# Bias rows spread on chip, a deferred x load and a new order of ScalarE in the start of a modulated feed-forward kernel

**Profiler page.** How to read it: one execution, slowest core, us unless ns; L and a number is a source line. 1 busy time by engine, 2 the same in 40 slices (tenths; PEclk the granted TensorE clock), 3 DMA queues, 4 the chain that set the end, 5 groups by cost and what they waited for, 6 DMA issues and landing times.

```text
span 1160.3 us, 19273 instructions
## 1 busy us (share of the span) xinstructions
PE 1152.3 (99%) x7003; PEld 947.8 (82%) x7003; DVE 581.1 (50%) x1401; ACT 210.7 (18%) x426; POOL 172.6 (15%) x158
## 2 busy tenths in 40 slices
PE   7999999999999999999999999999999999999999
PEld 6778888888888888888888888888888888888887
DVE  5545555445555455554455554455544556544541
ACT  4831111110111111111111111101111111111010
POOL 3311011110111110111100111101111101111010
DMA  9931211211211112112112121122121121121200
GB/s 335 390 109 55 76 56 56 74 50 61 75 56 56 56 54 75 63 50 75 55 56 75 56 56 66 45 75 70 53 65 56 54 75 56 56 72 50 65 37 37
DMA packets 50560, 88.55 MB, mean 76 GB/s; under 512 B 4945, under 2 KB 9201, under 8 KB 50417
## 3 DMA queue, kind: packets, MB, share of 16 engines
q1 hardware_dynamic: 50352, 88.26, 22.3%
q10 hardware_dynamic: 192, 0.08, 0.0%
HBM read 54.75 MB, written 33.57 MB: 76 GB/s over the span
## 4 chain that ended last, share of the span: by engine, by line
PE 97%; ACT 2%; DVE 0%; issue 0%; POOL 0%; ACTq 0%; POOLq 0%
PE main L533 80%; PE ring L424 10%; PE small L435 3%; PE ring L460 2%; ACT signs L304 2%; PE ring L469 1%; PE small L442 1%; PE main L477 0%; PE ring L566 0%; ACT halves L310 0%; PE small L446 0%; ACT L350 0%; PE ring L493 0%; DVE halves L607 0%; ACT exps L322 0%
## 5 line engine op out<-in xcount | busy, mean ns | idle before, releaser
L533 PE MATMUL main<-signs,halves 128*128 128x512 f32 x4096 | 961.7, 393 | 2.2 <-ACT signs L304 1.1
L533 PEld LDWEIGHTS main<-signs,halves 128*128 128x128 f32 x4096 | 760.0, 188 | 162.7 <-ACT signs L304 4.7
L270 POOL TENSOR_TENSOR xs<-xs,bias_rows 128x512 f32<-128x512 f32 x128 | 161.0, 1287 | 923.2 <-PE ring L424 908.3
L649 DVE TENSOR_TENSOR results<-main,out_scale 128x512 f32<-128x512 f32 x128 | 88.2, 689 | 309.4 <-PE main L533 211.3
L601 DVE TENSOR_TENSOR y<-ring,bias_y 128x512 f32<-128x512 f32 x128 | 88.4, 692 | 204.0 <-PE ring L424 201.1
L424 PEld LDWEIGHTS ring<-mixed,xs 128*128 128x128 f32 x1024 | 119.7, 192 | 2.5 <-issue 0.2
L424 PE MATMUL ring<-mixed,xs 128*128 128x128 f32 x1024 | 120.2, 275 | 0.0
L310 ACT ACTIVATE halves<-y 128x512 fp32r<-128x512 f32 x128 | 79.9, 633 | 172.9 <-DVE y L612 172.9
L318 ACT ACTIVATE gate_parts<-small 128x128 f32<-128x128 f32 x32 | 8.8, 276 | 562.7 <-PE small L435 562.7
L653 DVE TENSOR_TENSOR results<-results,xs 128x512 f32<-128x512 f32 x128 | 101.3, 791 | 13.3
L607 DVE TENSOR_TENSOR halves<-y,halves 128x512 fp32r<-128x512 f32 x128 | 88.0, 688 | 13.4 <-ACT halves L310 7.3
(11 more groups left out here) (73 smaller groups left out, 158.2 us busy)
## 6 DMA issues: line engine op xcount, KB each, us to landing
xs<-in_x SPq DMA_DIRECT2D x128, 256.0 KB, 3.1
out<-results SPq DMA_DIRECT2D x128, 256.0 KB, 2.5
w_loaded<-in_ffn_wT SPq DMA_DIRECT2D x16, 1024.0 KB, 9.1
bias_y<-bias_table SPq DMA_DIRECT2D x30, 64.0 KB, 3.6
bias_rows<-in_ffn_bias SPq DMA_DIRECT2D x1, 1024.0 KB, 13.1
out_scale<-in_scales SPq DMA_DIRECT2D x1, 512.0 KB, 5.0
mix_w<-in_mixT SPq DMA_DIRECT2D x1, 512.0 KB, 5.8
mlp_in<-in_mlp SPq DMA_DIRECT2D x1, 217.0 KB, 2.5
```

The costliest lines, as they stand in the source:

```text
L270: nc.gpsimd.tensor_tensor(xs[odd][:, columns(n)], xs[odd][:, columns(n)], bias_rows[:, columns(n)], ALU.add).then_inc(x_biased, 1)
L533: done = nc.tensor.matmul(main[n % 2][:, :], halves[odd][:, k, half, :], signs[:, n, k, :], start=(m % MM == 0), stop=(m % MM == MM - 1))
L649: nc.vector.tensor_tensor(results[n % 2][:, :], main[n % 2][:, :], out_scale[:, columns(n)], ALU.mult).then_inc(scaled, 1)
```

**Starting point.**

| what | value |
|---|---|
| time, median of 3 runs | 1163.87 us (1163.21 to 1164.04) |
| profiled execution: its own time, its span | 1162.18 us, 1160.3 us |
| busy share of the span: PE, DVE, ACT, POOL | 99%, 50%, 18%, 15% |
| share of the chain that ended last: main products, signs on ScalarE | 80%, 2% |
| 24 warm-up products at 9.91 us; 32 at 20.40 us | 2.74 us; 1.95 us |
| subtraction for the first low half, ahead of the first main product at 26.22 us | 25.38 us, 0.69 us |
| GpSimd's mix for the second batch ends | 21.8 us |
| bias rows: load issued; us to landing; GpSimd's first use | 23.55 us; 13.1 us; 36.73 us |
| weight loads: issue of the last nine; median to landing | 26.02 to 53.23 us; 9.1 us |
| ScalarE's last sign ends | 63.9 us |
| DMA share of the stretch from 26.2 to 66 us | 0.94, 349 GB/s |

**Computes.**

```python
h = gelu(cond @ W0 + b0); h = gelu(h @ W1 + b1)
att = softmax(h @ W2 + b2)                             # (32, 8)
agg_w = einsum('bk,koi->boi', att, weight[..., 0])     # (32, 128, 128)
y = einsum('boi,bih->boh', agg_w, x) + (att @ bias_k)[:, :, None]
yf = y.reshape(-1, 2048)
routing = softmax(yf @ gate_w.T, axis=1)               # (4096, 8)
in_scale = routing @ in_channel_scale                  # (4096, 2048)
out_scale = routing @ out_channel_scale
ffn = yf * in_scale @ sign(ffn_weight).T * out_scale + ffn_bias
out = x + ffn.reshape(x.shape)
```

**Patch.** The bias row of 8 KB is loaded into one partition (in y, which is free then) on ScalarE's queue. Four products of a row of ones with 512 columns of it spread it over the partitions; ScalarE copies them from PSUM to `bias_rows`. They stand where 16 and 24 warm-up products stood; the other warm-up products write a bank of their own, and the last 32 become 24. The loads of the first two column blocks of x of the third batch, with a row of `bias_y`, wait for the last piece of weights. ScalarE takes its signs at other places among its other work. The first column block of the first batch takes four high halves, then four low halves. VectorE's product for `stack` comes ahead of its first y sums, and the products behind the last batch read other patterns.

```diff
@@ -16,7 +16,6 @@
 NW = 512
 PARTS = 2
 DMA = 16
-WARM_UP = 24
 W_AHEAD = 3
 
 
@@ -103,6 +102,7 @@
         bias_kept = results[1][0:B, 0:P]
         mixed_b = results[1][:, P:2 * P]
         terms = [results[1][:, 2 * P:3 * P], results[1][:, 3 * P:4 * P]]
+        bias_row = y[0:1, :, :].rearrange("p c t -> p (c t)")
         bias_table = nc.dram_tensor("bias_table", (B, P), F32, kind="Internal").ap()
         scales_in = out_scale[:, 0:2 * NW].rearrange("p (s w) -> p s w", s=2)
         scales_high = out_scale[:, 2 * NW:4 * NW].rearrange("p (s w) -> p s w", s=2)
@@ -111,7 +111,9 @@
         main = [bank(f"main{i}") for i in range(2)]
         ring = [bank(f"ring{g}") for g in range(NG)]
         small = bank("small")
+        spare = bank("spare")
         gate_sum = small[:, 0:T]
+        bias_banks = [ring[0], ring[1], main[0], main[1]]
         bias_sum = small[:, 2 * T:3 * T]
         gate_turned = small[:, 3 * T:4 * T]
         first_att = small[:, 0:E]
@@ -123,6 +125,8 @@
         gates_in = sem("gates_in")
         scales_in_done = sem("scales_in_done")
         bias_in = sem("bias_in")
+        bias_spread = sem("bias_spread")
+        bias_rows_kept = sem("bias_rows_kept")
         x_in = [[sem(f"x_in{i}_{n}") for n in range(NB)] for i in range(2)]
         w_in = [sem(f"w_in{i}") for i in range(NB * NG)]
         w_signed = sem("w_signed")
@@ -218,10 +222,9 @@
                 if u == NG:
                     for n in range(NB):
                         sp.dma_start(xs[1][:, columns(n)], x[1, :, columns(n)]).then_inc(x_in[1][n], DMA)
-                if u == NG + 2:
-                    sp.dma_start(bias_rows[:, :], ffn_bias.partition_broadcast(P)).then_inc(bias_in, DMA)
 
             def step(b, pair, odd, more, early):
+                loading = early and odd == 0
                 for n in range(NB):
 
                     sp.wait_ge(result_ready, NB * b + n + 1)
@@ -229,13 +232,19 @@
                                  results[n % 2][:, :]).then_inc(stored[n % 2], DMA)
                     if isinstance(b, int) and b + 2 >= B:
                         continue
-                    sp.dma_start(xs[odd][:, columns(n)],
-                                 x[bass.ds(b + 2, 1), :, columns(n)].rearrange("o p w -> (o p) w"))\
-                      .then_inc(x_in[odd][n], DMA)
-                    if n == 0:
-                        sp.dma_start(bias_y[odd][:, :],
-                                     bias_table[bass.ds(b + 2, 1), :].rearrange("o t -> (o t)")
-                                     .partition_broadcast(P)).then_inc(bias_y_in[odd], DMA)
+                    if loading and n == 0:
+                        continue
+                    if loading and n == 1:
+
+                        sp.wait_ge(w_in[NB * NG - 1], DMA)
+                    for i in ((0, 1) if loading and n == 1 else (n,)):
+                        sp.dma_start(xs[odd][:, columns(i)],
+                                     x[bass.ds(b + 2, 1), :, columns(i)].rearrange("o p w -> (o p) w"))\
+                          .then_inc(x_in[odd][i], DMA)
+                        if i == 0:
+                            sp.dma_start(bias_y[odd][:, :],
+                                         bias_table[bass.ds(b + 2, 1), :].rearrange("o t -> (o t)")
+                                         .partition_broadcast(P)).then_inc(bias_y_in[odd], DMA)
 
             steps(sp, step)
             for i in range(2):
@@ -282,7 +291,7 @@
                 pool.wait_ge(second_mix, 2 * k)
                 nc.gpsimd.tensor_tensor(mixed[1][:, :], mixed[1][:, :], terms[k % 2], ALU.add).then_inc(second_mix, 1)
 
-            pool.wait_ge(bias_in, DMA)
+            pool.wait_ge(bias_rows_kept, NB)
             add_bias(0, 0)
 
             def step(b, pair, odd, more, early):
@@ -337,6 +346,7 @@
                 nc.scalar.activation(out_scale[:, columns(n)], ring[n][:, :], ACT.Copy).then_inc(out_scale_ready, 1)
 
 
+            act.dma_start(bias_row, ffn_bias.unsqueeze(0)).then_inc(bias_in, DMA)
             act.wait_ge(constants, 1)
             nc.scalar.activation(warm[:, :], ones[0:1, 0:1], ACT.Gelu).then_inc(warmed, 1)
 
@@ -351,21 +361,31 @@
             act.wait_ge(att_steps, 2)
             nc.scalar.activation(exps[0:B, :], logits[:, :], ACT.Exp, bias=top[0:B, :],
                                  accum_out=total[0:B, :]).then_inc(att_exp, 1)
+            for n in range(NB):
+                act.wait_ge(bias_spread, n + 1)
+                nc.scalar.activation(bias_rows[:, columns(n)], bias_banks[n][:, :], ACT.Copy)\
+                  .then_inc(bias_rows_kept, 1)
             keep_first_bias()
+            sign_pieces(1)
             act.wait_ge(bias_table_mm, 1)
             nc.scalar.activation(bias_kept, main[1][0:B, 0:P], ACT.Copy).then_inc(bias_table_kept, 1)
             act.wait_ge(bias_table_kept, 1)
             act.dma_start(bias_table, bias_kept).then_inc(bias_table_stored, DMA)
-            sign_pieces(4)
+            sign_pieces(3)
             keep_gate_parts(0)
             route_exps(0)
+            sign_pieces(4)
             act.wait_ge(bias_table_stored, DMA)
             act.dma_start(bias_y[1][:, :], bias_table[1, :].partition_broadcast(P)).then_inc(bias_y_in[1], DMA)
+            keep_route(0, 0)
             sign_pieces(5)
-            keep_route(0, 0)
-            for g in range(NG):
-                high(g, 0, 0)
+            high(0, 0, 0)
+            high(1, 0, 0)
+            sign_pieces(6)
+            high(2, 0, 0)
             sign_pieces(7)
+            high(3, 0, 0)
+            sign_pieces(8)
             for n in range(NB):
                 keep_out_scale(0, n, first=True)
 
@@ -373,7 +393,7 @@
                 q, nxt = b + 1, 1 - odd
                 loading = early and odd == 0
                 if loading:
-                    sign_pieces(SPB + 4)
+                    sign_pieces(SPB + 6)
                 if more:
                     keep_gate_parts(q)
                 if not loading:
@@ -381,16 +401,18 @@
                         keep_out_scale(b, n)
                 if not more:
                     return
+                if loading:
+                    sign_pieces(2 * SPB)
                 route_exps(q)
                 if loading:
-                    sign_pieces(2 * SPB + 2)
+                    sign_pieces(2 * SPB + 4)
                 keep_route(q, nxt)
-                if loading:
-                    sign_pieces(2 * SPB + 5)
                 for g in range(NG):
                     if loading:
-                        sign_pieces(2 * SPB + 7 + 3 * g)
+                        sign_pieces(2 * SPB + 7 + 2 * g)
                     high(g, q, nxt)
+                if loading:
+                    sign_pieces(NB * SPB)
 
             steps(act, step)
 
@@ -404,6 +426,7 @@
             def bias_table_product():
 
                 pe.wait_ge(att_kept, 2)
+                pe.wait_ge(bias_rows_kept, NB)
                 nc.tensor.matmul(main[1][0:B, 0:P], attT[:, :], mix_b, start=True, stop=True)\
                   .then_inc(bias_table_mm, 1)
 
@@ -474,7 +497,11 @@
             def keep_warm(rounds):
                 with pe.Fori(0, rounds):
                     for _ in range(8):
-                        nc.tensor.matmul(main[0][:, 0:P], unit[:, :], unit[:, :], start=True, stop=True)
+                        nc.tensor.matmul(spare[:, 0:P], unit[:, :], unit[:, :], start=True, stop=True)
+
+            def spread_bias(n):
+                nc.tensor.matmul(bias_banks[n][:, :], ones[0:1, :], bias_row[:, columns(n)], start=True, stop=True)\
+                  .then_inc(bias_spread, 1)
 
             pe.wait_ge(constants, 7)
             keep_warm(2)
@@ -484,7 +511,8 @@
             nc.tensor.matmul(ring[1][:, 0:B], w1, h1[:, :], start=True, stop=True).then_inc(hidden, 1)
             pe.wait_ge(gelu_done, 2)
             nc.tensor.matmul(ring[2][0:B, 0:E], h2[:, :], w2, start=True, stop=True).then_inc(hidden, 1)
-            keep_warm(2)
+            pe.wait_ge(bias_in, DMA)
+            spread_bias(0)
 
             pe.wait_ge(constants, CONSTANTS)
             pe.wait_ge(att_steps, 4)
@@ -495,9 +523,13 @@
             nc.tensor.matmul(ring[2][0:E, E:E + B], att[:, :], unit32[:, :], start=True, stop=True)\
               .then_inc(att_spread, 1)
 
-            keep_warm(WARM_UP // 8)
+            for n in range(1, NB):
+                spread_bias(n)
 
             for c in range(NC):
+                if c % GC == 0 and c // GC < 2:
+
+                    pe.wait_ge(bias_rows_kept, c // GC + 1)
                 if c // GC >= 2 and c % GC == 0:
 
                     pe.wait_ge(att_kept, c // GC - 1)
@@ -515,13 +547,16 @@
             route_transpose(0)
             pe.wait_ge(stacked, 1)
             in_scale(0, 0, first=True)
-            keep_warm(4)
+            keep_warm(3)
 
             def step(b, pair, odd, more, early):
                 q, nxt = b + 1, 1 - odd
                 loading = early and odd == 0
```

(17 more changed lines are left out.)

**Predicted.** TensorE bounds the unchanged steady loop; about 4.8 us around the first batch were open. Gains of 5.1, 0.7 and 0.66 us, bounded by 4.8 plus 0.7, less 2 to 3 us contention and idling: 2.6 us gained, 1161.3 us (1159.2 to 1163.6).

**Effect.** New time over old: 1.0036, so close to no change.

The changed kernel took 1167.75 us in the median of seven runs (1166.9 to 1167.85), the kernel before 1163.25 us beside it. The ratio is 1.0036 (95% interval 1.0025 to 1.0047): 4.5 us slower, where 1161.3 us was forecast. The profiled execution of the changed kernel took 1167.28 us, with a span of 1165.5 us. That of the kernel before, 1162.18 us, was a little shorter than all of its seven timed runs (1162.22 to 1164.04 us), so that the traces differ by 5.2 us in span and the medians by 4.5.

What follows compares the result with a forecast made beforehand.

Steps and rivals of the forecast that it cites:

- GpSimd's additions: Bias additions starting at 21.8 us instead of 36.7, mid first routing: two or three delayed VectorE casts cost 2 to 3 us.
- The spread products: Before the first batch: three at most some 1.5 us longer than the 24 warm-up products replaced, mostly hidden by ScalarE's gate copy.
- the sum: 5.1 us of gaps plus 0.7 and 0.66 us, bounded, less 2 to 3 us contention and little idling: 2.6 us gained.
- this way to slower: One-row products leave TensorE slow, first y products end 3 us late, plus contention: about 1165.5 us; slower had chance 0.07.
- The gain of the new orders: First batch's loading: signs in ScalarE's gaps, last high half three signs sooner, start on high halves; at most 4.8 plus 0.7 us.
- ScalarE's gaps: Idle 2.81 us before the gate copy and 2.29 us before the exponential; signs placed there fill 5.1 us.
- the two ends: First batch's main products: 0.7 us of a subtraction saved at the start, 0.66 us of TensorE's wait at the end.
- the wait of 0.66 us: TensorE, end of the first batch's main products: waits for a VectorE result behind the last low half; forecast to go.
- as the prediction assumed: Weights should keep up with the signs: the 1 MB bias load leaves their stream, the third batch's x no longer competes.

**Why the prediction was wrong.**

The forecast was 2.6 us gained; 4.5 us were lost. The main cause is the way the bias rows are spread: with the old bias load and warm-up products put back, and the old products at the end, the kernel took 1160.87 us, with the spread 1165.28 us, 4.4 us more. The larger part of it is the slow pace that one-row products leave TensorE at, the rest GpSimd's additions, which come earlier. The new products behind the last batch add 1.8 us. The rest of the change cost no time.

**The spread products were sized as at most 1.5 us and mostly hidden; they cost some 2.6 to 3 us of the time.** The step said that the three one-row products are at most 1.5 us longer than the 24 warm-up products they replace, and that ScalarE's later gate copy hides most of it. They took 5.4 us (9.99 to 15.40) instead of 2.7 (9.98 to 12.65). What the sum left out, and the prediction named only as a rival, is what the warm-up products had done for the products behind them: after one-row products TensorE stayed at its slow pace, and the first batch's y products with the two small bias products among them took 7.3 us (15.40 to 22.7) instead of 4.7. With the same four spread products made over 128 rows, zeros below the bias row, and GpSimd's additions out of the way, the pace doubled inside the spread products, eight records of y took 1.05 us instead of 2.08, the first main product came at 25.60 us instead of 29.31, and the kernel took 1159.85 us instead of 1162.86 (2.6 us less when each is taken beside the kernel before, which measured 1162.99 us there and 1164.02 us here). The prediction did name this way to slower, with 1165.5 us, and gave a slower kernel a chance of 0.07.

The Trainium skill, page "TensorE: Matmul & The Clock Gate", section "What's actually happening", says that the engine starts throttled and that activity releases it. The traces agree with that much: in the kernel before, the first 16 warm-up products took 1.86 us, and 32 of them later took 1.95. They add a difference: behind three products of one row and 512 columns, 5.4 us without a gap, the first sixteen records of y were slow (2.08 and 1.92 us for eight each); behind the same products over 128 rows it was a part of the first eight at most (1.42 and 1.05 us in two traces).

**The end was left out of the sum.** The diff gives the 19 products behind the last batch other patterns, and the prediction had no term for it. Nine of them now read and write neighbours in pairs and follow each other every 0.43 us instead of about 0.23, and they, not the last store, end the execution. Those patterns alone made the kernel before 1.8 us slower (1164.78 against 1162.99 us).

**GpSimd's additions were sized about rightly.** The step forecast 2 to 3 us from additions that start in the middle of the first routing. In the changed kernel they started at 22.8 us, a scalar product took 0.88 us instead of 0.23 and a cast 1.21 instead of 0.20, and with the additions moved behind the first low halves the time fell by 2.4 us (1165.28 to 1162.86). The traces show less: these two instructions lost 1.7 us, and with the additions moved the first main product comes 1.5 us sooner (30.78 to 29.31) and the third batch's y products as well (75.01 to 73.53). The other 0.9 us of the medians is seen in no trace. The page "SBUF — State Buffer" of the Trainium skill, section "Who interferes with whom", calls the port pair that the two engines share an exclusive lock, held for a whole instruction; the trace agrees, since of the four additions from 22.82 us on, 1.24 us each, the third and the fourth end at about 26.5 and 27.8 us, where the scalar product (26.57) and the cast (27.82) end as well.

**The gain of the new orders was real, and smaller than the gaps.** The step filled 5.1 us of ScalarE's gaps and added 0.7 and 0.66 us at the two ends, bounded by 5.5. With the old bias load and warm-up products put back, and the old products at the end, the rest of the change measured 3.2 us (ratio 0.9977). In the changed kernel its reasons hold: the gaps shrank from 2.81 and 2.29 us to 1.57 and 0.37, the first main product starts before the first subtraction has ended, the wait of 0.66 us went, and the stretch from the first main product to the third batch's y products takes 44.2 us instead of 46.3. What was missed is a new gap of 1.54 us on ScalarE: it waits for the first high half of the next batch, which stands behind a block's finish and 3.2 us of mixing on VectorE; its wait ahead of the copy to `routeT` has also grown, from 0.22 to 0.91 us. So not all of the time in the old gaps came back.

The orders need the bias load out of the weights' stream, as the prediction assumed. With the load back in it (and the old products at the end), the traced execution takes 47.3 us for that stretch (25.22 to 72.50), because the signs wait for weights, and gains nothing at its end over the trace of the kernel before. With the row spread by products over 128 rows, the additions moved and the same end, the stretch takes 44.2 us again (25.60 to 69.81), and the traced execution is 2.5 us shorter than that of the kernel before (1159.69 and 1162.18 us).

Together: with the old products at the end the changed kernel took 1165.28 us, 1.3 us more than the kernel before beside it (1164.02 us), which is the 4.4 us lost by the spread less the 3.2 us gained by the rest. The new products at the end add 1.8 us as measured in the kernel before, or 2.5 us as the changed kernel's own two medians give it (1167.75 and 1165.28 us, not measured beside each other). That makes 3.0 to 3.7 us. The measured 4.5 us stands against 1163.25 us for the kernel before, whose median varied by up to 1.0 us between groups of runs, so the rest is not a further cost that could be told from this variation. The two costs inside the spread, 2.4 us of additions and 2.6 to 3.0 us of pace, come to a little more than 4.4, but they lead to the kernel without the load in the weights' stream (ratio 0.9972), which is not told apart from the one with it (0.9977).

**What to carry to other kernels.**

Before a warm-up product is replaced by useful work, ask what it does for the products behind it: work of few rows may fill the same time and leave the engine slow, and the same work padded with zeros to full height may not. Where a change brings data earlier, look at what starts with it: an engine that had been waiting for them can collide with the critical chain of another. Read the whole diff into the sum, also the lines behind the last result; a few products there end the execution as surely as any.

**What the runs showed of the hardware.**

- Three one-row products with 512 columns, 5.4 us without a gap, left TensorE at its slow pace: the second eight records of y behind them took 1.91 to 1.92 us in three traces. Behind the same products over 128 rows, mostly zeros, they took 1.06 us in two traces. In one of these the pace doubled while the spread products ran (2.38 us for the last four records), in the other only behind them (3.62 us, then 1.42 us for the first eight records of y).
- In these stretches at the start the granted clock of the profile reads 1.00 (2.4 GHz) although eight records took 2.08 us in one kernel and 1.05 us in another; the pace has to be read from the durations. Later in an execution the column does follow it: 0.50 (1.2 GHz) behind an idle time of 3.36 us, where 24 warm-up products took 2.74 us instead of 1.51.
- Products whose moving operand and result step through neighbours in fours followed each other as fast as plain ones (about 0.23 us); in pairs they took 0.43 us, at a granted clock of 1.00. Whether the reading or the writing in pairs costs this was not separated. The Trainium skill, page "SBUF — State Buffer", section "Door 1: The DMA port swizzle", states lines of 16 bytes for SBUF, which four of these numbers fill; that fits. It also says that any access to PSUM that isn't contiguous slows products significantly; the fours, not contiguous in PSUM either, ran here at full pace, and the measurement decides.
